# Routed feed-forward stages: result stored by groups, second pair turned at once in a free bank, gather copies and weight splits shared by three engines

## What was changed

- `combine` of the second FFN gets a block of its own on SyncE: it stores groups 0 to 2 (four batches, 512 KB each) and the last four batches one by one (128 KB each), each after its addition. The final `store` is gone.
- `share_and_route` turns pair 1 right behind pair 0, into bank Y, which is free until the first down matmul. Its copies and its low part come ahead of the loop. Later pairs keep T and are asked for one place earlier relative to their wait, in both FFNs by one rule; the down matmuls are split in halves, with the turn of a pair between them. In the first FFN the normalisation of pair 2 and the statistics of pairs 4 and 5 move ahead of the loop, and those of pairs 6 and 7 to its first step.
- `gather`: VectorE copies the low results of the last two batches; GpSimd makes the high part of the first two experts' weights.

```diff
-        return [p for p in ((2 * t + 1, 2 * t + 2) if normed else (2 * t, 2 * t + 1)) if 0 < p < PAIRS]
+        return [p for p in (2 * t + 1, 2 * t + 2) if 2 <= p < PAIRS]
     def complete(t):
-        return [q for q in range(NQ) if 2 * q + 1 in arriving(t - 1)]
+        return [q for q in range(NQ) if (t == 1 if q == 0 else 2 * q + 1 in arriving(t - 1))]
+
+    first_bank = lambda p: Y if p == 1 else T
...
             need(act, s["lgt"], p // 2 - 1)
-            of_bank = T[:, :].rearrange("p (b n) -> p b n", b=TWO)
+            of_bank = first_bank(p)[:, :].rearrange("p (b n) -> p b n", b=TWO)
             nc.scalar.copy(xt_hi[:, TWO * p:TWO * p + TWO, :], of_bank)
...
         high(0)
+        high(1)
+        if NORMS == 2:
+            norm(2)
         for t in range(NB):
...
             two = slice(TWO * p, TWO * p + TWO)
-            nc.vector.tensor_tensor(xt_lo[:, two, :], T[:, :].rearrange("p (b n) -> p b n", b=TWO), xt_hi[:, two, :].bitcast(F32),
+            nc.vector.tensor_tensor(xt_lo[:, two, :], first_bank(p)[:, :].rearrange("p (b n) -> p b n", b=TWO), xt_hi[:, two, :].bitcast(F32),
                                     ALU.subtract).then_inc(s["xtl"], 1)
...
         low_x(0)
+        low_x(1)
+        for p in range(STATS + 1, min(STATS + 3, PAIRS)):
+            stats(p)
         for t in range(NB):
...
                 low_x(p)
-            for p in range(STATS + 2 * t + 1, min(STATS + 2 * t + 3, PAIRS)):
+            for p in range(STATS + 3, PAIRS if t == 0 else 0):
                 stats(p)
...
                 pe.wait_ge(s["xnp"] if p % 2 else s["xna"], (p - NORMS) // 2 + 1)
-            need(pe, s["xtl"], p)
+            need(pe, s["xtl"], p if p > 2 else p - 1)
             for t in range(TILES):
-                last = nc.tensor.transpose(T[:, 128 * t:128 * t + 128], xn_all[:, TILES * p + t, :], ident[:, :])
+                last = nc.tensor.transpose(first_bank(p)[:, 128 * t:128 * t + 128], xn_all[:, TILES * p + t, :], ident[:, :])
             last.then_inc(s["xt"], 1)
...
-        def down(b):
-            pe.wait_ge(s["hid"], b + 1)
-            if b % TWO == 0:
-                need(pe, s["yc"], b // TWO)
-            for half in range(NH):
-                at = D * (NH * (b % TWO) + half)
-                for t in range(FT):
-                    last = nc.tensor.matmul(Y[:, at:at + D], hid[b % 2][:, t, 128 * half:128 * half + 128],
-                                            w_down[:, t, :], start=(t == 0), stop=(t == FT - 1))
-            last.then_inc(s["y"], 1)
+        def down(b, half):
+            if half == 0:
+                pe.wait_ge(s["hid"], b + 1)
+                if b % TWO == 0:
+                    need(pe, s["yc"], b // TWO)
+            at = D * (NH * (b % TWO) + half)
+            for t in range(FT):
+                last = nc.tensor.matmul(Y[:, at:at + D], hid[b % 2][:, t, 128 * half:128 * half + 128],
+                                        w_down[:, t, :], start=(t == 0), stop=(t == FT - 1))
+            if half == NH - 1:
+                last.then_inc(s["y"], 1)
...
         turn(0)
+        turn(1)
         for t in range(NB + 1):
...
             if t > 0:
-                down(t - 1)
+                down(t - 1, 0)
             for p in arriving(t)[1:]:
                 turn(p)
+            if t > 0:
+                down(t - 1, 1)
             for q in complete(t):
...
+    def split_high_early(self, pool, e):
+        pool.wait_ge(self.s[f"w_in{e}"], 32)
+        self.nc.gpsimd.tensor_copy(self.w_hi[e % 2][:, :, :], self.w_in[e][:, :, :]).then_inc(self.s["w_hi"], 1)
+
     def split_low(self, pool, e, u):
...
-    SETS, BANKS = 3, 4
+    SETS, BANKS, BY_VECTOR = 3, 4, NB - 2
     sb = lambda name, shape, dt=F32: ctx.enter_context(nc.sbuf_tensor(tag + name, shape, dt))
...
         for e in range(weights.EARLY):
+            weights.split_high_early(pool, e)
             weights.split_low(pool, e, e)
...
             nc.scalar.copy(xg_hi[:, :, b, :], XH[b % BANKS][:, :].rearrange("p (e c) -> p e c", c=CAP)).then_inc(s["outh"], 1)
-            nc.scalar.copy(xg_lo[:, :, b, :], XL[b % BANKS][:, :].rearrange("p (e c) -> p e c", c=CAP)).then_inc(s["outl"], 1)
-            if b in (3, 7):
-                weights.split_high(act, b // 4, 0)
+            if b < BY_VECTOR:
+                nc.scalar.copy(xg_lo[:, :, b, :], XL[b % BANKS][:, :].rearrange("p (e c) -> p e c", c=CAP)).then_inc(s["outl"], 1)
...
             last.then_inc(s["hot"], 1)
+        for b in range(BY_VECTOR, NB):
+            dve.wait_ge(s["got"], b + 1)
+            nc.vector.tensor_copy(xg_lo[:, :, b, :], XL[b % BANKS][:, :].rearrange("p (e c) -> p e c", c=CAP))
...
             early.low(0)
+    if out is not None:
+        @blk.sync
+        def _(sp):
+            batches = [BQ * (q + 1) for q in range(NQ - 1)] + list(range(BQ * (NQ - 1) + 1, NB + 1))
+            for first, last in zip([0] + batches, batches):
+                sp.wait_ge(s["xadd"], last)
+                sp.dma_start(out.rearrange("b (t p) d -> p (b t) d", p=128)[:, NH * first:NH * last, :],
+                             x[:, NH * first:NH * last, :]).then_inc(s["stored"], 16)
+            sp.wait_ge(s["stored"], 16 * len(batches))
```

More of the change, by code:

```diff
@@ L715, in await_batch, with expert_choice_ffn @@
         eng.wait_ge(self.s[f"spread{b // self.BATCHES}"], 16)
-def expert_choice_ffn(nc, tag, hold, following, x, ident, front, ready, wg, wu, wd):
+def expert_choice_ffn(nc, tag, hold, following, out, x, ident, front, ready, wg, wu, wd):
     E, F, CAP = 16, 256, 32
@@ L748, in expert_choice_ffn @@
     with ExitStack() as sub:
-        combine(nc, tag + "c_", sub, x, iota, entry, eo_all, E, CAP, BQ, NQ, early)
+        combine(nc, tag + "c_", sub, x, iota, entry, eo_all, E, CAP, BQ, NQ, early, out)
     return early
@@ L1368, in norm, with combine @@
                                      ALU.mult).then_inc(self.s["xn"], 1)
-def combine(nc, tag, ctx, x, iota, entry, eo_all, E, CAP, BQ, NQ, early):
+def combine(nc, tag, ctx, x, iota, entry, eo_all, E, CAP, BQ, NQ, early, out):
     RING = 8
@@ L1375, in combine @@
     Y = [[ctx.enter_context(nc.psum_tensor(tag + f"Y{u}{r}", [128, 512], F32)) for r in range(BQ)] for u in range(2)]
-    s = ctx.enter_context(semaphores(nc, tag, "mix used xadd"))
+    s = ctx.enter_context(semaphores(nc, tag, "mix used xadd stored"))
     if early:
@@ L1880, in distance_buckets @@
     return hot
[L1883 to L1888, removed]
 def build(nc, t, out):
@@ L1903, in build @@
                 nc, ctx, arena, normed, t["b_wqk"], t["b_wv"], t["b_wout"], t["b_bout"], t["cos"], t["sin"]),
-                x, ident, front, False, t["wg"], t["wu"], t["wd"])
+                None, x, ident, front, False, t["wg"], t["wu"], t["wd"])
             with ExitStack() as ctx:
@@ L1907, in build @@
         with ExitStack() as hold:
-            expert_choice_ffn(nc, "f2_", hold, None, x, ident, front, True, t["wg"], t["wu"], t["wd"])
-        store(nc, x, out)
+            expert_choice_ffn(nc, "f2_", hold, None, out, x, ident, front, True, t["wg"], t["wu"], t["wd"])
 def rotation():
```

## What the kernel has to compute

```python
def _L0_ffn_ref(hidden_states, gate_w, Wg, Wu, Wd, Ws_g, Ws_u, Ws_d):
    cap = int(s * F_C / e)                       # 32 of 256 tokens, 16 experts
    logits = jnp.einsum('bsd,ed->bse', hidden_states, gate_w)
    scores = jax.nn.softmax(logits, axis=-1).transpose(0, 2, 1)
    topk_w, topk_idx = jax.lax.top_k(scores, cap)
    x_tok = jnp.take_along_axis(hidden_states[:, None, :, :], topk_idx[..., None], axis=2)
    g = jnp.einsum('becd,efd->becf', x_tok, Wg)
    u = jnp.einsum('becd,efd->becf', x_tok, Wu)
    h = jax.nn.gelu(g, approximate=False) * u
    eo = jnp.einsum('becf,edf->becd', h, Wd) * topk_w[..., None]
    flat = flat.at[flat_idx].add(eo.reshape(-1, d))
    gs = jnp.einsum('bsd,fd->bsf', hidden_states, Ws_g)
    us = jnp.einsum('bsd,fd->bsf', hidden_states, Ws_u)
    shared = jnp.einsum('bsf,df->bsd', jax.nn.gelu(gs, approximate=False) * us, Ws_d)
    return out + shared

x = x + _L0_attn_a_ref(_layernorm(x, axis=-1), ...)
x = x + _L0_ffn_ref(_layernorm(x, axis=-1), ...)
x = x + _L0_attn_b_ref(_layernorm(x, axis=-1), ...)
x = x + _L0_ffn_ref(_layernorm(x, axis=-1), ...)
return x
```

## Where the time went without the edit

| what | before |
|---|---|
| time, median of 3 runs | 1306.15 us (1305.36 to 1307.13) |
| the profiled execution, its own time | 1307.27 us |
| its span in the profile | 1305.4 us |
| granted TensorE clock, mean | 0.982 |
| TensorE / VectorE / ScalarE / GpSimd busy | 92% / 68% / 60% / 60% |
| first FFN: first matmuls of the shared expert | 316.9 us |
| first FFN: gather | about 372 to 397 us |
| second FFN: first turn, first matmuls of the shared expert | 1107.1, 1109.8 us |
| second FFN: last matmul of the shared expert, first one-hot tile | 1162.6, 1164.2 us |
| second FFN: `experts` starts | 1185.3 us |
| `combine`: last four additions | 1293.76 to 1295.17 us |

### Its profile

How to read it: one execution, slowest core, us unless ns; L and a number is a source line. 1 busy time by engine, 2 the same in 40 slices (tenths; PEclk the granted TensorE clock), 3 DMA queues, 4 the chain that set the end, 5 groups by cost and what they waited for, 6 DMA issues and landing times. The chain is left out here.

```text
span 1305.4 us, 37412 instructions
## 1 busy us (share of the span) xinstructions
PE 1206.5 (92%) x12874; PEld 976.3 (75%) x12874; DVE 893.0 (68%) x2938; ACT 787.7 (60%) x2215; POOL 776.7 (60%) x865
## 2 busy tenths in 40 slices
PE   5999999997889987999999999999999996899996
PEld 3666666665878886778787788887878775787886
DVE  3787888876663465777778777777777873474455
ACT  3898998996663322666667666666666662645310
POOL 4666556655812214888898888888889874432200
PEclk9999999998999999999999999999999999999998
DMA  8000000000023220000000000000000000022202
GB/s 169 5 1 1 0 1 0 0 1 2 1 90 93 77 85 2 2 2 2 0 0 0 0 0 0 0 0 0 0 0 0 0 1 2 1 90 69 85 17 68
DMA packets 33809, 28.26 MB, mean 22 GB/s; under 512 B 3867, under 2 KB 30268, under 8 KB 33724
## 3 DMA queue, kind: packets, MB, share of 16 engines
q1 hardware_dynamic: 31388, 25.61, 6.9%
q10 hardware_dynamic: 2336, 1.57, 0.7%
HBM read 24.65 MB, written 2.52 MB: 21 GB/s over the span
## 5 line engine op out<-in xcount | busy, mean ns | idle before, releaser
L1731 ACT ACTIVATE f_eo_all<-b_S,b_shift 128x256 f32<-128x256 f32 x512 | 237.3, 482 | 196.4 <-DVE b_shift L1795 196.4
L1532 POOL TENSOR_TENSOR f_eo_all<-f_eo_all,b_r_sum 128x512 f32<-128x512 f32 x256 | 261.1, 1041 | 95.6 <-DVE b_r_sum L1802 95.2
L1795 DVE TENSOR_REDUCE b_shift<-b_S 128x2 f32<-128x512 f32 x256 | 158.8, 682 | 51.0 <-PE b_S L1623 51.0
L236 POOL TENSOR_TENSOR a_prob<-a_prob,a_shift 128x256 f32<-128x256 f32 (+1 forms) x128 | 103.3, 828 | 115.2 <-DVE a_shift L522 115.2
L1632 PE MATMUL b_K<-identity,f_eo_all 128*128 128x128 f32 x1024 | 134.4, 277 | 7.7 <-ACT b_v L1718 4.2
L318 PE MATMUL a_K<-identity,a_prob 128*128 128x128 f32 x768 | 120.7, 282 | 8.4 <-DVE a_o L534 7.9
L1632 PEld LDWEIGHTS b_K<-identity,f_eo_all 128*128 128x128 f32 x1024 | 111.2, 141 | 23.0 <-issue 14.0
L1647 PE MATMUL b_K<-f_eo_all,b_v 128*64 128x256 f32 x1024 | 124.6, 385 | 1.8 <-DVE f_eo_all L1807 1.8
L1121 POOL TENSOR_TENSOR f_w_w_lo<-f_w_w_in,f_w_w_hi 128x512 fp32r<-128x512 f32 x32 | 41.6, 1299 | 136.9 <-ACT f_w_w_hi L1117 136.9
L1731 ACT ACTIVATION_READ_ACCUMULATOR f_eo_all<-b_S,b_shift 128x1 f32 x512 | 108.8, 212 | 0.0
L522 DVE CUSTOM_DVE_ANT_0 a_prob<-a_S,a_bias 128x256 f32<-128x256 f32 x256 | 107.5, 420 | 0.0
(11 more groups left out here) (237 smaller groups left out, 3198.9 us busy)
## 6 DMA issues: line engine op xcount, KB each, us to landing
normed<-f_l_rows SPq DMA_DIRECT2D x16, 256.0 KB, 5.3
f_w_w_in<-wg SPq DMA_DIRECT2D x32, 128.0 KB, 2.3
f_w_w_in<-wu SPq DMA_DIRECT2D x32, 128.0 KB, 2.3
f_w_w_down<-wd SPq DMA_DIRECT2D x32, 128.0 KB, 2.1
out<-tokens SPq DMA_DIRECT2D x1, 2048.0 KB, 8.7
a_bias<-a_bias_by_distance SPq DMA_DIRECT2D x16, 64.0 KB, 3.8
a_bias<-a_bias_by_distance ACTq DMA_DIRECT2D x16, 64.0 KB, 5.8
b_w_in<-b_wqk SPq DMA_DIRECT2D x1, 768.0 KB, 5.4
```

Source lines behind the costliest of these rows:

```text
L236: last = nc.gpsimd.tensor_tensor(two, two, shift[:, GH * (g % 2):GH * (g % 2) + 2, t:t + 1].broadcast_to([128, 2, cols.stop - cols.start]) ...
L1532: nc.gpsimd.tensor_tensor(prob[at][:, :, :], prob[at][:, :, :], r, ALU.mult).then_inc(s["scaled"], 1)
L1731: last = nc.scalar.activation(prob[at][:, t, :], S[i][:, N * t:N * t + N], ACT.Exp, bias=shift[:, at, t:t + 1], accum_out=total[:, at, t:t ...
L1795: nc.vector.tensor_reduce(shift[:, at, :], S[i][:, :].rearrange("p (t k) -> p t k", t=NH), AX.X, ALU.max, negate=True).then_inc(s["mx"], 1)
```

## Measured

New time over old: 0.9908, so faster.

The changed kernel takes 1295.01 us (median of 4 runs, 1293.58 to 1296.43) against 1306.64 us (4 runs, 1305.36 to 1309.43). The ratio is 0.9908, 95% interval 0.9886 to 0.9931: 12 us less, between 9 and 15.

The account below looks back on a forecast made before the run. The change was taken to act at three places, each between barriers on the path to the end. Savings of 6 (end) + 2.5 (gathers) + 2.5 + 1.5 (starts) = 12.5 us gave 1293.7 us, range 1290.5 to 1297.5.

Parts of the forecast that it names:

- the end of the kernel: Behind the last addition: only 128 KB left to store, less 0.5 to 1 us for queued small stores and barrier; gives 6 us.
- The rival that the small stores land as slowly as the large one: At the kernel's end: small stores land as slowly as the large one, part of a 1309 us case; slower overall: 0.01.
- The starts: Start of both shared-expert stages: an early second pair removes most TensorE idling, 2.5 us in the second FFN, 1.5 in the first.
- The worry: First FFN's start: reordered statistics and normalisation delay VectorE and ScalarE, busy GpSimd passes it on; part of 1309 us; slower: 0.01.
- The gathers: End of both gathers: VectorE and ScalarE finish some 0.7 us behind the last matmul; 1.3 us, twice, 2.5 us.
- at its old pace: In both gathers: VectorE's one-hot tiles keep TensorE's pace unchanged, so nothing beyond 1.3 us each is gained.

## Afterwards

### Why the prediction was right, and where it was not

**The main cause of the measured gain is the end of the kernel.** The prediction said that after the last addition only 128 KB would be left to store instead of 2 MB, for 6 us. From the last addition to the end of the span it was 10.2 us before and 3.7 after, 6.5 us less: the last store lands in 2.0 us where the single one took 8.7. With the grouped stores as the only change the kernel took 0.9959 of the time (0.9943 to 0.9974), with 3.7 us from the last addition to the end. This step held, with two things that the prediction did not say. The last four additions come within 1.4 us, so when the last one ends none of the four small stores has landed, 512 KB in all; SyncE issues one every 0.5 us, and the last goes out 0.5 us behind its addition. And while the stores run, the last twelve batches take 19.0 to 20.5 us in the five profiled kernels that have them and 18.7 to 18.9 us in the three that don't, which takes back 0.1 to 1.8 us, 0.7 us in the kernel with the stores alone. The rival that the small stores land as slowly as the large one fell.

**The starts held.** Said was: TensorE waits for one bank to be emptied by ScalarE and VectorE, and a second pair turned at once takes most of this away, 2.5 us in the second FFN and 1.5 in the first, where the normalisation holds it up too. The stages became 2.26 and 1.47 us shorter, and with this change alone the kernel took 0.9961 of the time (0.9944 to 0.9977). In the second stage TensorE's turns waited 3.3 us for the bank before and 0.6 us after, and 3.5 us of idle time went in the first 20 us. In the first stage what went was 3.1 us of waiting for ScalarE's normalisation, while 2.1 us of waiting for the bank came in; which of the moved steps did it, the runs don't separate. The worry, that the normalisation of pair 2 ahead of the first gelu and the busy GpSimd would eat the gain of the first FFN, did not come true.

**The gathers missed.** Said was: the one-hot tiles of VectorE keep TensorE at its old pace, both engines end 0.7 us behind the last matmul, 1.3 us is won twice (put into the sum as 2.5 us, not 2.6). The tail was read rightly, though its gain was put somewhat too high: from the last gather matmul to the first expert matmul the time fell by 1.23 and 0.89 us. The step that failed is "at its old pace". The one-hot tiles set the pace, and the weight splits moved to GpSimd run at the start of the gather, in one stretch of 4.2 us; VectorE made seven tiles in 5.78 us there instead of in about 2.8. At full clock the gather's matmuls take 15.99 us in a kernel without this part and 16.94 and 17.03 us in kernels with it; with 1.7 us lost to half clock, 17.5 us without it and 17.9 to 18.4 us with it. Alone, the gather's part was worth nothing that can be measured (0.9993, 0.9973 to 1.0012). With the weights' cast back on ScalarE, and the rest of the change kept, the matmuls of the first gather took 16.00 us at full clock and the tail 1.77 us. The subtractions had been on GpSimd before, one at a time, and each had held up one tile by 1 us, as they still do; the new casts take 0.6 to 0.8 us, and each doubles the time to the next tile (0.82 and 0.75 us instead of 0.40). The Trainium skill says in "SBUF — State Buffer", section "Who interferes with whom", that VectorE in a two-port mode and GpSimd exclude each other for a whole instruction and don't share the bandwidth. The trace agrees as far as it goes: a one-hot tile started beside a GpSimd operation lasts up to 1.5 us instead of 0.48. No row shows in which mode VectorE worked.

**What the sum left out: the clock.** Behind most barriers TensorE runs at half clock for a while, and where such a stretch lies changes from one execution to the next. In the kernel after, the first 45 us of rotary attention lost 8.5 us to half clock against 3.4 before, and its first batch took 3.3 us longer, although its code had not changed. With twelve matmuls that nothing reads laid across the boundary the clock stayed up and the batch took 70.8 us instead of 73.9, though the kernel as a whole, at 1296.45 us, did not come out faster. In other places the kernel after had less half clock: its first `experts` took 75.86 us instead of 77.38. In the profiled pair the blocks with no forecast of their own (both `experts` and `combine`, and the start of rotary attention) came out 1.7 us longer together: +0.69 and +3.31 in the first `combine` and the start of rotary attention, -1.52 and -0.80 in the first `experts` and in the second `experts` and `combine`. Each of the four differences has the sign of its change in half clock; the last also holds what the stores took back.

**How the sum came out.** The forecast had 12.5 us, the profiled pair 10.8: the end gave 6.5 us instead of 6, the starts 3.7 instead of 4, the gathers 2.0 instead of 2.5, and all the rest, for which there was no term, took 1.5 us. So the forecast of 1293.7 us lay 1.3 us below the measured 1295.0. That the gathers came so near to their term is luck: 1.7 us less was lost to half clock in the first one. Compared at the same loss, this part made a gather's matmuls 0.4 to 1.0 us longer and its tail 0.9 to 1.2 us shorter, which leaves an estimated 0 to 0.8 us per gather, and with it alone nothing could be measured. How much the clock took of the medians isn't known, since the runs of one kernel spread over 2 to 9 us.

What stays open: why the stretches fall where they do. The same kernel gave 1293.6 us twice and 1296.4 us twice. Open too is what holds TensorE up while the stores run.

### What to carry to other kernels

Store a result in the groups in which it becomes final, so that little is left to store behind the last sum. Most of the gain is in the groups that go out early: by the landing times here, one last store of 512 KB (3.2 us) in place of four of 128 KB (the last issued 0.5 us late, 2.0 us) would cost an estimated 0.7 us, which no run measured. Before work goes to GpSimd, see which VectorE operation it will run beside, and whether that one sets TensorE's pace; a copy on an engine with slack can cost more than on the busy one (here 0.8 us in one gather). Compare stages at the same granted clock before a difference of 1 to 3 us is put down to an edit, and expect short stages behind a barrier to move by that much on their own.

### What was not expected of the hardware

- How much is lost to half clock behind a boundary differs between executions of the same code. The second shared expert took 56.2, 58.8 and 59.2 us in three kernels in which it was the same code, with 3.4, 7.3 and 7.9 us lost.
- A single-input cast of 128x512 on GpSimd (0.61 and 0.80 us) beside a VectorE tensor_scalar from bf16 to fp32r doubles the step to the next one, from 0.40 to 0.82 and 0.75 us; a subtraction brings it to 1.4 us.
- Twelve matmuls that nothing reads, laid where TensorE would mostly have stood still, made the first batch of rotary attention 3.1 us shorter.
- Beside the stores from SyncE TensorE was slower: the last twelve batches took 19.0 to 20.5 us at full clock in five kernels, and 18.7 to 18.9 us in three without them.
